# Adding an output bias per partition on GpSimd instead of over a PSUM bank on VectorE, in a four-layer graph network kernel

## The chip, the cores and the metric

The kernel runs on one core of a Trainium2 chip. The metric is the device time of one launch in microseconds (us), the median of three runs of the kernel before: 1053.7 us (1053.43 to 1053.84). The engines are named as the profile names them: PE is TensorE (PEld its weight loads), DVE VectorE, ACT ScalarE, POOL GpSimd, SP the engine whose queue issues most of the transfers.

## The reference, cut to what matters

64 graphs of 128 nodes with 256 features go through four layers, each followed by a layer normalisation of input plus output. Layer 0 is one attention head, layer 1 an attention head over 128 features, layer 2 a graph convolution, layer 3 four attention heads, then a fifth attention and a feed-forward block. The change touches the end of layer 3:

```python
h = jax.nn.elu(_gat_heads(enc_inputs, adj, W_heads, a_heads))
out = _gat_heads(h, adj, W_out[None], a_out[None])[:, 0]
out = jax.nn.elu(out)
ffn = jnp.maximum(out @ w1 + b1, 0.0) @ w2 + b2
y = ffn + out
mu = jnp.mean(y, axis=-1, keepdims=True)
var = jnp.var(y, axis=-1, keepdims=True)
return (y - mu) / jnp.sqrt(var + LN_EPS) * ln_gamma + ln_beta
```

In the kernel `out` is called o, `b2` is fb2, `w1` and `w2` are ff1 and ff2.

## The kernel before, in words

Two graphs make one unit (G = 2), so there are 32 units. Every product that has to be accurate is made from a high and a low part (`_h`, `_l`) of its operands, in the type fp32r; transposes and a few small products are plain fp32. Each of the five engines runs one long program written by hand as a list of steps: a loop over turns t, in which the line `u.main(6, d_ff2)` means "in turn t do the step d_ff2 of unit t - 6". The first number is the lag. `early`, `main` and `late` give the place of a step for units 0 to 3, 4 to 27 and 28 to 31, `at` gives one for all units, `unit(n, ...)` for unit n alone. The order of the lines in each engine's list is the order of the instructions on that engine. Nothing else schedules the work: engines meet by semaphores only.

Steps are named by layer group: `a_` is layer 0, `b_` layers 1 and 2, `c_` the four heads of layer 3, `d_` the output attention and the feed-forward block. Groups a, b, c and d have two PSUM banks each (bank_a0, bank_a1 and so on; the profile leaves the numbers out).

The feed-forward tail is this chain. `d_elu` (DVE, L1670) makes o_s, transposed: features on the partitions, nodes along the free axis. `d_output_high` (ACT, L1282) and `d_output_low` (POOL, L507) split it, `d_ff1` makes ff1 times o, `d_relu` (ACT) adds the first bias per partition. `d_ff2` (PE) accumulates into bank_a0 the product with ff2 and, at L983, four transposes of o_s, which is how "+ out" is done; `d_ff2_low` closes the bank. `d_sum3` (DVE, L1677) adds fb2, spread over all partitions, to the whole 128x512 bank. Then come `statistics` (L1533), `moments`, `d_gamma` (L1684), `d_sum4` (L1696), a second round of statistics, and `d_norm4` on ACT (L1175), and the result is stored.

At the start of the program the attention vectors are needed on all partitions. `spread_row` (L722) does that with a product of a column of ones and one row: 128x512, one row of contraction. Two such spreads serve layers 0 to 2, four the heads (`spread_head`), one the output attention (`spread_out`). `attend` (DVE, L1708) then multiplies a weight by a spread vector and sums, which gives the extra columns of each weight. `spare` (L718) is a product of the identity with itself whose result nobody reads; it fills time in which PE has nothing to do.

## Time and profile before

| | |
|---|---|
| Median of three runs | 1053.7 us |
| Profiled execution, whole | 1054.39 us |
| Its span, first to last instruction | 1052.6 us |
| PE busy | 1026.2 us, 97% |
| ACT busy | 840.3 us, 80% |
| POOL busy | 752.2 us, 71% |
| DVE busy | 738.7 us, 70% |
| Share of PE in the chain that ended last | 94% |
| Mean granted clock of PE | 0.994 |

Durations are from one profiled execution whose own time is 0.69 us above the median. A line of the timeline gives start, duration, engine, line, operation, what is written and read, the shape and the number of instructions in the group; a bracket gives the idle time ahead of it and what ended that. An fp32 product takes two passes and so two records. Matmuls are pipelined, so the durations of neighbours overlap: what a group costs is the difference between its start and the next one's.

### The profile page before, as it was taken

How to read it: one execution, taken by the hardware profiler on the slowest of the kernel's cores; microseconds unless marked ns; L12 is line 12 of the kernel's file. 1: busy time of each engine (PE TensorE's matmuls, PEld its weight loads, DVE VectorE, ACT ScalarE, POOL GpSimd, SP SyncE). 2: the span in 40 equal slices, each digit the busy share in tenths (PEclk: the TensorE clock that was granted, in tenths of full speed). 3: DMA queues.
4: the chain of work that ended last, by engine and by line, in shares of the span. 5: the costliest groups of instructions: out<-in, count | busy, mean ns of one | idle time of the engine just before them, and what ended most of it. 6: DMA issues, size and time to landing. Idle time of an engine off the chain costs nothing.

```text
span 1052.6 us, 24664 instructions
## 1 busy us (share of the span) xinstructions
PE 1026.2 (97%) x8126; PEld 1004.8 (95%) x8126; DVE 738.7 (70%) x3193; ACT 840.3 (80%) x2540; POOL 752.2 (71%) x1011
## 2 busy tenths in 40 slices
PE   7899999999999999999999999999999999999995
PEld 5689999999999999999999999999999999999994
DVE  4786777776777767677776767777676777777643
ACT  2587888888888888888888888888888888888762
POOL 2676778777777777777777777777777777777762
PEclk9899999999999999999999999999999999999998
DMA  6100010011111001111100011110011111000000
GB/s 196 31 21 22 21 31 11 23 31 31 31 32 31 11 22 31 31 32 31 32 8 25 31 32 31 31 31 7 26 31 32 31 31 32 17 15 2 11 12 31
DMA packets 39555, 30.83 MB, mean 29 GB/s; under 512 B 2434, under 2 KB 39426, under 8 KB 39427
## 3 DMA queue, kind: packets, MB, share of 16 engines
q1 hardware_dynamic: 39136, 29.11, 9.3%
q8 instruction: 65, 1.06, 0.4%
q14 instruction: 62, 0.51, 0.2%
q10 hardware_dynamic: 292, 0.15, 0.1%
HBM read 20.86 MB, written 8.39 MB: 28 GB/s over the span
## 4 chain that ended last, share of the span: by engine, by line
PE 94%; DVE 3%; POOL 2%; ACT 1%; issue 1%; ACTq 0%; POOLq 0%; DVEq 0%
PE bank_c L692 28%; PE bank_d L692 24%; PE bank_a L692 20%; PE bank_b L692 7%; PE bank_c L881 3%; PE bank_c L894 2%; PE bank_a L983 1%; PE bank_b L685 1%; PE bank_d L685 1%; PE bank_d L708 1%; PE bank_d L703 1%; PE bank_b L703 1%; PE bank_a L703 1%; PE bank_b L708 1%; PE bank_a L708 1%
## 5 line engine op out<-in xcount | busy, mean ns | idle before, releaser
L496 POOL TENSOR_TENSOR h_l<-h_s,h_h 128x512 fp32r<-128x512 f32 x128 | 163.7, 1290 | 12.6 <-ACT h_h L1267 12.6
L1661 DVE SCALAR_TENSOR_TENSOR h_s<-elu,bank_c 128x512 f32<-128x512 f32 x128 | 87.3, 685 | 71.2 <-POOL elu L517 70.6
L1235 ACT COPY proj<-bank_c 128x344 f32<-128x344 f32 x192 | 86.3, 450 | 63.1 <-PE bank_c L692 61.1
L692 PE MATMUL bank_c<-p_t,proj 128*128 128x128 f32 x1024 | 134.1, 278 | 1.9 <-ACT p_t L1255 1.2
L692 PEld LDWEIGHTS bank_c<-p_t,proj 128*128 128x128 f32 x1024 | 122.2, 191 | 3.9 <-ACT p_t L1255 2.3
L435 POOL TENSOR_TENSOR norm_rstd<-norm_var_eps,half_c 128x2 f32<-128x2 f32 x160 | 110.4, 696 | 8.0
L517 POOL TENSOR_SCALAR elu<-elu 128x512 f32<-128x512 f32 x128 | 78.7, 624 | 43.0 <-ACT elu L1260 42.9
L692 PE MATMUL bank_d<-wo_h,h_h 128*128 128x258 f32 x512 | 104.7, 286 | 0.0
L692 PE MATMUL bank_d<-wo_l,h_h 128*128 128x258 f32 x512 | 102.9, 282 | 0.0
L692 PE MATMUL bank_c<-wh_h,xt_h 128*128 128x344 f32 x384 | 101.6, 345 | 1.0 <-DVE h_s L1661 0.5
L1249 ACT ACTIVATE p<-z,neg_max 128x128 f32<-128x128 f32 x256 | 100.3, 409 | 0.0
L692 PE MATMUL bank_c<-wh_h,xt_l 128*128 128x344 f32 x384 | 91.8, 320 | 0.1
L692 PE MATMUL bank_c<-wh_l,xt_h 128*128 128x344 f32 x384 | 91.4, 319 | 0.0
L1260 ACT ACTIVATE elu<-bank_c 128x512 f32<-128x512 f32 x128 | 75.4, 600 | 18.8 <-PE bank_c L692 18.7
L1546 DVE TENSOR_SCALAR x<-bank_a,norm_moments,norm_rstd 128x256 f32<-128x256 f32 x128 | 63.6, 538 | 36.5 <-POOL norm_rstd L435 36.5
L490 POOL TENSOR_TENSOR p<-p,rsum 128x512 f32<-128x512 f32 x64 | 66.6, 1042 | 31.4 <-DVE rsum L1654 31.0
L1241 ACT ACTIVATE z<-z,proj 128x128 f32<-128x128 f32 x256 | 82.0, 394 | 2.5 <-DVE bank_c L1502 2.4
L1267 ACT CAST h_h<-h_s 128x512 fp32r<-128x512 f32 x128 | 79.6, 628 | 4.2 <-DVE h_s L1661 4.2
L692 PEld LDWEIGHTS bank_d<-wo_h,h_h 128*128 128x128 f32 x512 | 80.9, 189 | 0.0
L692 PEld LDWEIGHTS bank_d<-wo_l,h_h 128*128 128x128 f32 x512 | 79.7, 190 | 0.0
L463 POOL TENSOR_TENSOR x_l<-x,x_h 128x512 fp32r<-128x512 f32 x32 | 41.0, 1281 | 52.0 <-ACT x_h L1211 52.0
L1502 DVE CUSTOM_DVE_ANT_0 z<-bank_c,mask 128x128 f32<-128x128 f32 x256 | 65.9, 314 | 10.6 <-PE bank_c L881 8.3
(193 smaller groups left out, 3304.2 us busy)
## 6 DMA issues: line engine op xcount, KB each, us to landing
xt_s<-x_t_in_dram SPq DMA_DIRECT2D x64, 128.0 KB, 2.2
x<-x_in_dram SPq DMA_DIRECT2D x32, 256.0 KB, 3.2
out_dram<-result SPq DMA_DIRECT2D x32, 256.0 KB, 3.3
wh_stage<-wh_in_dram SPq DMA_DIRECT2D x4, 256.0 KB, 4.8
h_s<-wo_in_dram SPq DMA_DIRECT2D x1, 1024.0 KB, 8.7
p<-w_t_in_dram SPq DMA_DIRECT2D x1, 512.0 KB, 7.2
p_t<-ff_in_dram SPq DMA_DIRECT2D x2, 256.0 KB, 6.7
w_s<-w_in_dram SPq DMA_DIRECT2D x1, 256.0 KB, 2.9
```

The costliest lines, as they stand in the source:

```text
L435: pool.tensor_tensor(norm.rstd[:, :], norm.var_eps[:, :], half_c[:, :], ALU.pow)\
L490: pool.tensor_tensor(p3[:, b, :, :], p3[:, b, :, :], rsum3[:, b, :].unsqueeze(2).to_broadcast([P, H, P]), ALU.mult)\
L496: pool.tensor_tensor(h_l[:, h, :, :, :], h_s[:, h, :, :, :], h_h[:, h, :, :, :].bitcast(F32), ALU.subtract).then_inc(h_lo, 1)
L517: pool.tensor_scalar(elu3[:, h % 2, :], elu3[:, h % 2, :], 1.0, -1.0, ALU.mult, ALU.add)\
L692: last = nc.tensor.matmul(dst, left, right, start=(opens and not adds and k == 0), stop=(closes and k == len(pairs) - 1))
L1235: nc.scalar.copy(proj3[:, b, third * FILL:(third + 1) * FILL], (bank_c1 if k else bank_c0)[:, 0:FILL]).then_inc(head_proj_kept, 1)
L1241: last = nc.scalar.activation(z3[:, b, h, :], z3[:, b, h, :], ACT.Prelu, bias=proj3[:, b, h:h + 1], alpha=SLOPE_L3)
L1249: last = nc.scalar.activation(p3[:, b, h, :], z3[:, b, h, :], ACT.Exp, bias=neg_max3[:, b, h:h + 1], accum_out=sum3[:, b, h:h + 1])
L1260: nc.scalar.activation(elu3[:, h % 2, :], (bank_c0, bank_c1)[h % 2][:, :], ACT.Exp)\
L1267: nc.scalar.copy(h_h[:, h, :, :, :], h_s[:, h, :, :, :]).then_inc(h_hi, 1)
L1502: return nc.vector.tensor_tensor_reduce(z, d, mask[:, :], 1.0, LOWEST, ALU.add, ALU.max, top)
L1661: nc.vector.scalar_tensor_tensor(h_s[:, h, :, :, :].rearrange("p c b n -> p (c b n)"), elu3[:, h % 2, :], 0.0, (bank_c0, bank_c1)[h % 2][: ...
```

## The change

The bias is no longer added to the bank. A copy o_b = o_s + fb2 is made on POOL, with fb2 as one number per partition (o_s is transposed, so a feature is a partition), and the four transposes that go into ff2's bank take o_b instead of o_s. `d_sum3` is gone; `statistics` of norm3 waits for ff2 itself. PE waits for o_b ahead of the first of the transposes. `d_elu`, which overwrites o_s, waits for o_b and for ff1 of the unit before, where it waited for ff2.

```diff
+            def d_output_bias(s):
+                if not s.again:
+                    pool.wait_ge(vec_in, 16 * VECTORS)
+                pool.wait_ge(o_made, s.n)
+                if s.again:
+                    pool.wait_ge(ff2_out, s.before)
+                for c in range(DC):
+                    last = pool.tensor_scalar(o_b[:, c, :], o_s[:, c, :], fb2_c[:, c:c + 1], None, ALU.add)
+                last.then_inc(o_biased, 1)
...
+                    if b == 0:
+                        pe.wait_ge(o_biased, s.n)
                     for c in range(DC):
-                        nc.tensor.matmul(bank_a0[:, b * D + c * P:b * D + (c + 1) * P], o_s[:, c, rows],
+                        nc.tensor.matmul(bank_a0[:, b * D + c * P:b * D + (c + 1) * P], o_b[:, c, rows],
...
             def statistics(s, norm):
-                dve.wait_ge(norm.summed, s.n)
+                dve.wait_ge(ff2_out if norm is norm3 else norm.summed, s.n)
...
             def d_elu(s):
                 dve.wait_ge(elu_low4, s.n)
                 if s.again:
-                    dve.wait_ge(ff2_out, s.before)
+                    dve.wait_ge(o_biased, s.before)
+                    dve.wait_ge(ff1_out, s.before)
...
-            def d_sum3(s):
+            def d_gamma(s):
                 if not s.again:
                     dve.wait_ge(vec_in, 16 * VECTORS)
-                dve.wait_ge(ff2_out, s.n)
-                nc.vector.tensor_tensor(norm3.y[:, :, :], norm3.y[:, :, :],
-                                        fb2_bc[:, :].unsqueeze(1).to_broadcast([P, G, D]), ALU.add)\
-                    .then_inc(norm3.summed, 1)
-
-            def d_gamma(s):
...
-LAST_LAG = 9
+LAST_LAG = 8
...
-                u.at(0, load_heads)
+                u.at(2, load_heads)
+                u.at(1, load_l2)
...
-                u.at(0, spread_head, 0)
-                u.at(1, spread_head, 1)
-                u.at(1, spread_head, 2)
+                u.at(2, spread_head, 0)
+                u.at(2, spread_head, 1)
+                u.at(3, spread_head, 2)
```

The lists of all five engines are written anew with it. Three places of the order matter below.

The first is PE from its first instruction on. `proj,ones` is a spread; `ident` alone is a spare. Before:

```order
L718 MATMUL bank_a<-ident 128x128 x5
L722 MATMUL bank_b<-proj,ones 128x512 x2
L722 MATMUL bank_c<-proj,ones 128x512 x2
L722 MATMUL bank_d<-proj,ones 128x512
L718 MATMUL bank_a<-ident 128x128 x6
L692 MATMUL bank_a<-w_h,xt_h 128x258 x2
...
L703 MATMUL bank_a<-ident,proj 128x128 x2
L718 MATMUL bank_b<-ident 128x128 x9
L708 MATMUL bank_a<-ident,att_p 128x128 x2
L692 MATMUL bank_a<-proj,att_p_t 128x256 x2
L718 MATMUL bank_b<-ident 128x128 x15
```

And PE's first instructions now:

```order
L733 MATMUL bank_a<-ident 128x128 x5
L737 MATMUL bank_b<-proj,ones 128x512 x2
L733 MATMUL bank_a<-ident 128x128
L707 MATMUL bank_a<-w_h,xt_h 128x258 x2
...
L718 MATMUL bank_a<-ident,proj 128x128 x2
L737 MATMUL bank_c<-proj,ones 128x512 x2
L733 MATMUL bank_b<-ident 128x128 x4
L723 MATMUL bank_a<-ident,att_p 128x128 x2
L707 MATMUL bank_a<-proj,att_p_t 128x256 x2
L737 MATMUL bank_d<-proj,ones 128x512 x2
L733 MATMUL bank_b<-ident 128x128 x5
```

Three of the five spreads ahead of unit 0's first projection and five of its six spares left that place; two head spreads now stand behind unit 0's scores, two behind its mix.

The second is POOL in a turn in the middle. Before:

```order
L522 TENSOR_SCALAR elu<-elu 128x512 [waits elu_exp4]
L517 TENSOR_SCALAR elu<-elu 128x512 [waits elu_exp3]
L507 TENSOR_TENSOR o_l<-o_s,o_h 128x512 [waits o_hi]
L517 TENSOR_SCALAR elu<-elu 128x512 [waits elu_exp3]
L435 TENSOR_TENSOR norm_rstd<-norm_var_eps,half_c 128x2 [waits norm4_scaled]
L441 TENSOR_TENSOR norm_shift<-norm_shift,norm_rstd 128x2 [waits norm4_scaled]
L496 TENSOR_TENSOR h_l<-h_s,h_h 128x512 [waits h_hi]
L512 TENSOR_TENSOR relu_l<-relu_s,relu_h 128x512 [waits relu_hi]
L517 TENSOR_SCALAR elu<-elu 128x512 [waits elu_exp3] x2
```

And POOL at the same place now:

```order
L534 TENSOR_SCALAR elu<-elu 128x512 [waits elu_exp4]
L431 TENSOR_TENSOR norm_var_eps<-norm_moments,eps_c 128x2 [waits norm2_averaged]
L437 TENSOR_TENSOR norm_rstd<-norm_var_eps,half_c 128x2 [waits norm2_scaled]
L509 TENSOR_TENSOR o_l<-o_s,o_h 128x512 [waits o_hi]
L529 TENSOR_SCALAR elu<-elu 128x512 [waits elu_exp3] x2
L437 TENSOR_TENSOR norm_rstd<-norm_var_eps,half_c 128x2 [waits norm4_scaled]
L519 TENSOR_SCALAR o_b<-o_s,fb_c 128x256 [waits ff2_out,o_made]
L519 TENSOR_SCALAR o_b<-o_s,fb_c 128x256
L498 TENSOR_TENSOR h_l<-h_s,h_h 128x512 [waits h_hi]
L529 TENSOR_SCALAR elu<-elu 128x512 [waits elu_exp3] x2
L524 TENSOR_TENSOR relu_l<-relu_s,relu_h 128x512 [waits relu_hi]
```

The first head's elu step moved behind o_l; the two bias instructions are new; relu_l moved behind the last two elu steps.

The third is PE near the end, where unit 31's head weights are transposed (`ident,p`). Before:

```order
L703 MATMUL bank_d<-ident,proj 128x128 x2
L692 MATMUL bank_c<-wh_h,xt_h 128x344 x2
...
L718 MATMUL bank_b<-ident 128x128 x8
L708 MATMUL bank_d<-ident,att_p 128x128 x2
L692 MATMUL bank_c<-wh_h,xt_h 128x344 x2
...
L692 MATMUL bank_d<-att_p_t,proj 128x128 x4
L894 MATMUL bank_c<-ident,p 128x128 x8
L718 MATMUL bank_b<-ident 128x128 x2
```

And PE there now:

```order
L718 MATMUL bank_d<-ident,proj 128x128 x2
L707 MATMUL bank_c<-wh_h,xt_h 128x344 x2
...
L909 MATMUL bank_c<-ident,p 128x128 x4
L733 MATMUL bank_b<-ident 128x128 x8
L723 MATMUL bank_d<-ident,att_p 128x128 x2
L707 MATMUL bank_c<-wh_h,xt_h 128x344 x2
...
L707 MATMUL bank_d<-att_p_t,proj 128x128 x4
L909 MATMUL bank_c<-ident,p 128x128 x4
L733 MATMUL bank_b<-ident 128x128 x3
```

Half of the eight transposes moved ahead of the eight spares, and two spares became three.

## Rows read from the trace of the kernel before

**Rows 1.** The page: busy time of each engine, and the chain that ended last.

```profile
PE 1026.2 (97%) x8126; PEld 1004.8 (95%) x8126; DVE 738.7 (70%) x3193; ACT 840.3 (80%) x2540; POOL 752.2 (71%) x1011
PE 94%; DVE 3%; POOL 2%; ACT 1%; issue 1%; ACTq 0%; POOLq 0%; DVEq 0%
```

**Rows 2.** Windows: from:to, length, busy (instructions) per engine, PEclk, DMA, GB/s.

```profile
9.62:12.82 3.20, 3.20 (x16) 3.20 (x16) 0.50 (x4) 0.00 (x0) 0.00 (x0) 1.00 0.64 191
26.47:33.30 6.83, 5.90 (x24) 4.86 (x24) 3.94 (x24) 3.65 (x8) 3.27 (x2) 0.50 0.13 38
213.70:859.00 645.30, 645.30 (x5210) 641.23 (x5209) 468.38 (x2040) 542.44 (x1660) 483.08 (x650) 1.00 0.10 28
```

**Rows 3.** Pieces of the chain: two that repeat each turn, sixteen turns apart.

```profile
336.47 2.83 PE bank_a L692 x24
828.19 2.83 PE bank_a L692 x24
```

**Rows 4.** Timeline of PE, 0 to 29 us.

```profile
1.76 2.50 PE L718 MATMUL bank_a<-ident 128*128 128x128 f32 x10 [1.76 <-POOL ident L673]
7.78 1.91 PE L722 MATMUL bank_d<-proj,ones 1*128 1x512 f32 x2
9.62 2.93 PE L718 MATMUL bank_a<-ident 128*128 128x128 f32 x12
12.20 0.77 PE L692 MATMUL bank_a<-w_h,xt_h 128*128 128x258 f32 x2
13.05 0.41 PE L692 MATMUL bank_a<-w_l,xt_h 128*128 128x258 f32 x2
13.29 0.40 PE L692 MATMUL bank_a<-w_h,xt_h 128*128 128x258 f32 x2
14.64 0.43 PE L703 MATMUL bank_a<-ident,proj 128*128 128x128 f32 x2 [0.46 <-ACT proj L1191]
18.70 0.38 PE L708 MATMUL bank_a<-ident,att_p 128*128 128x128 f32 x2
20.51 3.51 PE L718 MATMUL bank_b<-ident 128*128 128x128 f32 x30
25.09 0.66 PE L685 MATMUL bank_b<-ident,x 128*128 128x128 f32 x4 [1.07 <-DVE x L1546]
26.92 2.10 PE L692 MATMUL bank_b<-w_s,xt_s 128*128 128x130 f32 x8
```

**Rows 5.** Timeline of ACT and DVE at the start.

```profile
17.35 0.20 ACT L1163 ACTIVATION_READ_ACCUMULATOR att_p<-bank_a,att_neg_max 128x1 f32 x1
8.01 0.16 DVE L1922 TENSOR_TENSOR w_l<-w_s,w_h 128x4 fp32r<-128x4 f32 x1 [0.26 <-ACT w_h L1311]
```

**Rows 6.** Groups by form, POOL and DVE: busy us, mean ns.

```profile
L517 POOL TENSOR_SCALAR elu<-elu 128x512 f32<-128x512 f32 x128 | 78.7, 624 | 43.0 <-ACT elu L1260 42.9
L458 POOL TENSOR_TENSOR rsum<-att_rsum,has_neighbour 128x2 f32<-128x2 f32 x32 | 6.3, 196 | 18.4 <-DVE att_rsum L1527 18.3
L1677 DVE TENSOR_TENSOR bank_a<-bank_a,fb_bc 128x512 f32<-128x512 f32 x32 | 22.0, 688 | 7.1 <-PE bank_a L692 7.1
```

**Rows 7.** Timeline of one turn in the middle, 528 to 537 us.

```profile
530.24 1.30 POOL L507 TENSOR_TENSOR o_l<-o_s,o_h 128x512 fp32r<-128x512 f32 x1
532.75 1.05 PE L692 MATMUL bank_c<-p_t,proj 128*128 128x128 f32 x8
535.88 0.38 PE L983 MATMUL bank_a<-ident,o_s 128*128 128x128 f32 x2
```

**Rows 8.** Timeline of the last two units.

```profile
986.79 2.05 PE L692 MATMUL bank_c<-p_t,proj 128*128 128x128 f32 x16 [0.78 <-ACT p_t L1255]
1009.71 0.44 PE L708 MATMUL bank_d<-ident,att_p 128*128 128x128 f32 x2 [0.49 <-POOL att_p L501]
1042.45 0.70 DVE L1677 TENSOR_TENSOR bank_a<-bank_a,fb_bc 128x512 f32<-128x512 f32 x1 [6.63 <-PE bank_a L692]
1043.19 0.76 DVE L1533 BATCH_NORM_STATS2 norm_stats<-bank_a 128x6 f32<-128x256 f32 x2
```

More of the change, by code:

```diff
@@ L579, in turn @@
[L579 to L590 removed]
+                u.main(5, c_elu_less, 3)
@@ L1030, in turn @@
+                u.main(6, d_turn)
+                u.unit(30, 6, spare, 8, bank_b0)
+                u.unit(31, 6, spare, 13, bank_b0)
+                u.late(6, d_turn)
+                u.late(3, b_transpose)
+                u.early(4, b_conv_project_low, 1)
+                u.early(6, d_turn)
+                u.main(3, b_transpose)
                 u.late(5, c_project, 5)
-                u.unit(0, 3, spare, 15, bank_b1, L1_READ)
+                u.at(3, spread_head, 2)
+                u.at(3, spread_head, 3)
@@ L1046, in turn @@
+                u.early(3, b_project)
+                u.late(5, c_mix, 1)
+                u.late(3, b_scores)
+                u.main(5, c_mix, 1)
+                u.unit(31, 6, spare, 11, bank_b0)
+                u.late(6, d_ff1)
                 u.early(5, c_mix, 0)
-                u.late(5, c_turn, 0)
-                u.late(3, b_project)
+                u.main(3, b_scores)
+                u.early(5, c_mix, 1)
+                u.main(2, a_project)
                 u.early(3, b_scores)
-                u.late(5, c_turn, 1)
@@ L1094, in turn @@
-                u.early(4, c_project, 0)
-                u.early(3, b_mix)
-                u.main(4, c_project, 0)
-                u.early(5, d_project, 0)
-                u.late(2, a_turn)
+                u.late(2, a_scores)
+                u.main(5, c_mix, 3)
+                u.at(4, c_transpose)
+                u.early(6, d_ff2)
+                u.unit(31, 6, spare, 7, bank_b0)
+                u.late(6, d_ff2)
+                u.late(3, b_mix)
+                u.early(2, a_scores)
+                u.at(2, spread_head, 0)
@@ L1108, in turn @@
+                u.early(5, d_project, 0)
+                u.main(4, c_project, 2)
+                u.main(4, c_scores, 1)
+                u.unit(0, 2, spare, 4, bank_b1, L1_READ)
+                u.early(2, a_turn)
                 u.main(5, d_project_low, 0)
+                u.early(4, c_project, 2)
+                u.early(4, c_scores, 1)
                 u.early(5, d_project_low, 0)
-                u.main(2, a_turn)
-                u.main(4, c_project, 2)
-                u.late(4, c_project, 2)
@@ L1811, in turn @@
-                u.late(3, b_statistics)
-                u.late(6, d_sum3)
-                u.early(5, c_elu, 3)
-                u.main(2, neg_max, att0)
-                u.late(4, c_top, 0)
-                u.late(2, invert, att0)
-                u.late(3, b_moments)
-                u.early(6, d_sum3)
-                u.late(6, statistics, norm3)
+                u.at(5, c_elu, 3)
+                u.main(6, statistics, norm3)
+                u.main(3, b_sum)
+                u.late(2, neg_max, att0)
@@ L1820, in turn @@
+                u.late(3, b_sum)
+                u.early(6, statistics, norm3)
+                u.main(6, moments, norm3)
+                u.late(3, b_statistics)
+                u.early(2, neg, att0)
+                u.early(6, moments, norm3)
+                u.early(3, b_second_statistics)
+                u.late(4, c_top, 0)
+                u.early(2, neg_max, att0)
+                u.main(3, b_statistics)
                 u.early(3, b_sum)
-                u.early(6, statistics, norm3)
@@ L1827, in turn @@
                 u.main(4, c_top, 0)
+                u.main(2, invert, att0)
+                u.late(3, b_moments)
+                u.early(3, b_moments)
+                u.late(6, statistics, norm3)
+                u.main(4, c_neg, 0)
+                u.main(6, d_gamma)
+                u.late(2, invert, att0)
                 u.late(4, c_neg, 0)
-                u.early(6, moments, norm3)
+                u.main(4, c_neg_max, 0)
+                u.early(4, c_top, 0)
+                u.early(4, c_neg, 0)
@@ L1898, in turn @@
-                u.late(5, invert, att4)
-                u.early(4, c_invert, 1)
-                u.early(3, b_conv_sum)
-                u.early(3, statistics, norm2)
-                u.late(4, c_invert, 0)
                 u.late(2, a_norm)
```

753 lines of the change are left out of this document (363 added, 390 removed).

## The prediction

> **What bounds the kernel now.** I read the page first: PE is busy 97% of the span and makes up 94% of the chain that ended last, with no other engine over 80% [rows 1]. The windows say where the other 3% lies. From 213.70 to 859 us PE is busy in every one of 645.30 us [rows 2], and the chain repeats every (828.19 - 336.47) / 16 = 30.73 us [rows 3]. 32 units of 30.73 us are 983.4 us; the remaining 1052.6 - 983.4 = 69.2 us are start and end. So a change of DVE's or POOL's load is worth nothing in the middle unless it makes PE wait there, and what can be won lies in the 69.2 us. At the start they are a relay of unit 0 and unit 1 through all engines, with spares and spreads in PE's gaps and a stretch at half clock; at the end a last relay of unit 31 from its final products to the stored result.
>
> **The middle of the run: 0.** The change leaves PE's products as they were: four transposes of o_b for four of o_s. DVE loses 688 ns per unit [rows 6], 22.0 us over the run, which is worth nothing there, since DVE was at 70%. POOL gains two 128x256 TENSOR_SCALAR. The trace has that operation at 128x512 with 624 ns and the smallest POOL operations (128x2) with 196 ns [rows 6]; one of 128x256 lies between them, so two cost 0.39 to 1.25 us. I take the middle of the line between the two, 0.41 us each, 0.82 us a unit and 26 us over the run. That lifts POOL from 752 to 778 us of about 1050, or 74%.
>
> The trace shows a bias-like addition on DVE at 688 ns for 128x512, reading PSUM, and POOL's two-input 128x512 operation at 1.30 us [rows 6, 7]. The Trainium skill, GPSIMD Engine Reference, section 3.1 (Elementwise — side-by-side cycle accounting), says to keep elementwise work on DVE since POOL needs about 2.6 cycles per element for two inputs against one on DVE; by that rule the move would be a loss of some 0.6 us of engine time a unit. The trace agrees for two inputs, but the row for one input plus a constant is 624 ns, so the loss is 0.13 us of engine time, and by either number it is time of an engine that is not the bound.
>
> Is the cover real? The transposes of o_s begin at 535.88 [rows 7]. The new order puts o_l, two elu steps (0.62 each), one norm step (0.69) and then the bias on POOL. o_l began at 530.24; even so late, 530.24 + 1.30 + 1.24 + 0.69 + 0.82 = 534.3, which is 1.6 us ahead of the transposes. Behind the bias stand h_l, two elu steps and relu_l; relu_l is needed for the low product of ff2, which now stands behind another head projection, and my count leaves it some 0.7 us. The tightest place is the elu step of head 0, which moved behind o_l. PE needs its result when it starts the mix of heads 2 (at 532.75 [rows 7]). o_h now precedes the head's exponential on ACT, so o_l can begin some 0.9 us earlier than 530.24, at about 529.35; elu ends at 531.3, DVE has 0.4 us of other work and 0.6 us of its own: 532.3, or 0.45 us early. I take 0 us for the middle, with 0 to 6 us as its bounds: a gain is excluded because PE has no idle time there.
>
> **The end: -1.5 us.** The last unit's relay loses `d_sum3` whole: PE's last product ends, DVE adds at 1042.45, and the statistics begin at 1043.19 [rows 8]. They can now begin at 1042.45, so 0.74 us come off, and nothing else fills them. The bias of that unit stands on POOL between o_s and o_l, where POOL waited for o_h anyway; if POOL's 0.82 us outlast that wait by 0.1 us, the number is 0.6. I take -0.7. Before it, PE waits in units 30 and 31 for p_t (0.78) and for att_p (0.49) [rows 8]. The new order puts half of the head transposes ahead: four cost 0.44 us, fill the 0.49 us wait and leave only the other half ahead of the p_t copy. I count 0.44 there and 0.3 to 0.4 for the shorter wait behind: -0.8, between 0 (another wait follows at once) and -1.3 (both waits vanish).
>
> **The start: -2 + 0.5 = -1.5 us.** Unit 0's first projection starts at 12.20 [rows 4]. The last of its operands, w_l, is ready at 8.01 + 0.16 = 8.17 [rows 5]. It is late because PE spends the time from the end of the first spares (1.76 + 2.50) to 9.62 on five spreads, the last of them from 7.78, and then six spares [rows 4]. In the new order the two spreads of bank_b end at about 7.8, where bank_d's began, one spare ends at 8.2, and the projection starts 4.0 us earlier. How much arrives depends on PE's clock. The twelve passes of the spares from 9.62 to 12.20 take 0.215 us each, the thirty from 20.51 take 0.117: the first is the rate of 1.2 GHz, the second that of 2.4 GHz, though the window's column says 1.00 for both [rows 2, 4]. So here the durations are to be read and not that column. PE was busy without a break from 1.76 and became fast only between 12.20 and 13.05 (from 13.05 a pair of products takes 0.24 us), some 3 us after the one-row spreads had given way to full tiles. It was slow again from 26.47 to 33.30 (0.50 in the row), behind the 1.07 us wait for x and one spread [rows 2, 4].
>
> With all of the start at 1.2 GHz: projection 8.2 to 10.9, scores at 11.4 (the 0.46 us copy between them [rows 4]), two spreads of 9.62 - 7.78 = 1.8 us at most, to about 15.2, four spares of 0.43 us to 16.9. The exponentials need 17.55 - 14.64 = 2.9 us from the scores [rows 4, 5] and are ready at 14.3, so PE itself is late. The transposes of the weights come at 16.9 (18.70 before). Before, the mix had ended 1.8 us behind them, at 20.51; slow, its four records take 0.9 us more, so it ends at 19.6, and x comes 25.09 - 20.51 = 4.6 us later, at 24.1, but PE has two spreads and five spares (5.6 us) until 25.1. Before it was 25.09. Three more spares put layer 1's projection at 27.0; before it was 26.92 [rows 4]. In that case the whole 4 us are eaten: 0.
>
> With 2.4 GHz from about 12.8 us on, as before, PE is in time everywhere and the weights' transposes come at 15.0, 3.7 us earlier; if the slow stretch from 26.47 then also goes, layer 1's projection (its eight records, 2.10 us slow, take half of that fast) and unit 1's layer 0 projection (six pairs, 0.24 us each fast and up to twice that slow) give 1.1 us each: -5.9.
>
> I take a value between them. The stretch of full tiles that begins at 15.2 (spares, transposes, mix) lasts to 19.5 with one wait of 0.5; I expect the rise at its end. Then the next two spreads and spares are fast, x is not held up (24.1, -1.0), and unit 1's projection is reached in a fast stretch or warms earlier, another -1.0. That gives -2.0, with 0 and -5.9 as its ends.
>
> Against it go two costs. On POOL a ff_l split of 1.3 us and a wo_l split of 2.2 us now stand ahead of unit 0's head probabilities, and on DVE a 1.4 us group of `attend` stands between the two conv_l of unit 0. Both reach PE by my count of the starts with 0.2 to 0.5 us, while x_l, now ahead of wh_l, is 0.4 us earlier. Net +0.5, between 0 and +1.2. The changed order of the first loads (w2 ahead of the head weights) delays the latter by about 2 us, and they are read at 19 us and later: 0.
>
> **Sum.** Against its own time of 1054.39 us: 0 - 0.7 - 0.8 - 2.0 + 0.5 = -3.0, so 1051.4; the profiled execution stood 0.69 us above the median, so the median goes from 1053.7 to 1050.7 us.
>
> **The rivals.**
>
> *The clock stays low through unit 0.* For it: PE was busy for 11 us before it became fast, with the spreads in the middle of them, and the change takes 17 of the spares around unit 0 away or puts one-row spreads in their place. Against it: the full tiles from 15.2 to 19.5. The start then gives 0 + 0.5, the end -1.5: 1052.7, no change that can be told.
>
> *The clock is high for all of the start.* For it: PE is now busier with real work between 8.2 and 11. The profile shows the rise some 3 us into full tiles, and here 8.2 - 0.4 to 10.9, 3.1 us of them, stand before the first wait. The Trainium skill, TensorE: Matmul & The Clock Gate, section "What's actually happening", has it that the default is throttled and that activity releases the throttle; by that rule PE, busy from 1.76 on, would be fast before unit 0 is projected. The trace agrees only in part: PE was busy through the spreads and stayed slow. The time in this case: -5.9 + 0.5 - 1.5 = -6.9, 1046.8.
>
> *POOL becomes late in the middle, and the kernel is slower.* The place is the elu step of head 0 behind o_l. The margin I count is 0.45 us. If o_h comes late on ACT, or POOL is still in the norm steps ahead of o_l, PE waits at the mix of heads 2 in each of the 24 middle units. It decides from 0.45 us on; 0.25 us beyond it cost 24 x 0.25 = 6.0 us, and with the -3.0 above the time is 1056.7. For it: POOL's list has 0.8 us more and o_l ahead of elu. Against it: POOL idles 43.0 us in all just before these steps [rows 6], 1.3 us a unit.
>
> *The bias doesn't leave the last relay,* because PE waits for o_b instead. o_b needs 0.82 us from o_s, ff2's transposes come 5 us later; I give it nothing of its own.
>
> **How the numbers follow.** A measurement of this kernel can tell about 0.2%, 2.1 us, from no change: the bounds are 1051.6 and 1055.8. Chances: the forecast (1049 to 1052) 0.45, the low clock (1052 to 1053.5) 0.27, the high clock (1045.5 to 1049) 0.15, POOL late 0.13. Faster by more than 2.1 us: 0.40 of the 0.45, and the 0.15: 0.55. Slower by more than 2.1 us: 0.10 of the last case. The rest, 0.35, is within. The range leaves out half of the high clock's case and half of the slow one: 1047.0 to 1055.0.
>
> **What the profile of the changed kernel would show.** The middle: a period of 30.73 us and PE busy in the whole of the stretch, no wait on o_b or on h_s. The end: the statistics of norm3 stand directly behind PE's last product, and the 0.78 us wait on p_t in unit 30 is shorter. The start: the first projection at 8.2, and the start of unit 0's b_transpose between 21.4 and 25.1, which measures the clock's part; a window around 26 to 33 us at 0.50 would speak for the low clock. I am wrong if the period is not 30.73, or if the start of the full stretch shifts by more than the clock explains. In particular the bias alone would then be worth its 0.7 us and the rest of the difference would come from the order.

## The result, and the profile after

The changed kernel takes 1063.4 us, median of six runs (1060.17 to 1065.19); the kernel before took 1053.9 us beside it (1053.43 to 1056.29). The ratio is 1.0082, 95% interval 1.0064 to 1.0101: slower by 0.8%, where 1050.7 (range 1047.0 to 1055.0) was forecast. The profiled execution took 1065.19 us.

The page of the changed kernel, beside [rows 1]:

```profile
PE 1035.4 (97%) x8098; PEld 1007.7 (95%) x8098; DVE 741.6 (70%) x3161; ACT 843.8 (79%) x2540; POOL 808.9 (76%) x1075
PE 89%; POOL 4%; DVE 4%; issue 1%; ACT 1%; ACTq 0%; POOLq 0%; DVEq 0%
```

Its groups by form on POOL (busy us, mean ns, then idle time ahead), beside [rows 6]:

```profile
L529 POOL TENSOR_SCALAR elu<-elu 128x512 f32<-128x512 f32 x128 | 78.2, 623 | 7.9 <-ACT elu L1276 7.6
L519 POOL TENSOR_SCALAR o_b<-o_s,fb_c 128x256 f32<-128x256 f32 x64 | 59.1, 932 | 2.0 <-DVE o_s L1689 2.0
L509 POOL TENSOR_TENSOR o_l<-o_s,o_h 128x512 fp32r<-128x512 f32 x32 | 41.0, 1281 | 15.1 <-ACT o_h L1298 15.1
L503 POOL TENSOR_TENSOR att_p<-att_p,att_rsum 128x256 f32<-128x256 f32 x32 | 19.7, 615 | 30.4 <-DVE att_rsum L1545 30.4
```

POOL gained 56.7 us, and the bias is the cause: one of its two instructions takes 932 ns for 256 elements per partition, where the elu step takes 623 ns for 512. The shape is not what makes it dear: an operation of 128x256 with two inputs, `att_p`, takes 615 ns. A unit pays 1.86 us instead of the forecast 0.82. PE's share of the chain fell from 94% to 89%, POOL's rose from 2% to 4%. DVE is busy for 741.6 us, 2.9 more than before, although its additions of 22.0 us are gone; e2 below, which has the new order and the additions, stands at 760.7, so this is the order's.

Where in the run it counts is best seen with one mark per unit. I take the start of the first transpose into ff2's bank (o_s before, o_b after) and the differences of these starts; each column is us, and the column "31 to end" is from unit 31's mark to the end of the last instruction. The rows of the experiments are told of below.

| profiled execution | unit 0 at | 0 to 3 | 3 to 5 | 5 to 27 | 27 to 31 | 31 to end | span |
|---|---|---|---|---|---|---|---|
| before | 105.41 | 92.39 | 61.47 | 676.59 | 105.01 | 11.70 | 1052.6 |
| after | 105.40 | 92.57 | 62.78 | 678.18 | 113.50 | 10.97 | 1063.4 |
| e1 bias behind elu, late units | 105.27 | 92.57 | 62.70 | 677.40 | 109.62 | 10.95 | 1058.5 |
| e5 as e1, relu_l ahead of h_l | 103.05 | 92.56 | 62.77 | 678.24 | 106.47 | 10.97 | 1054.1 |
| e2 order alone | 105.33 | 92.51 | 61.91 | 676.13 | 105.96 | 11.69 | 1053.5 |
| e11 order, copy made, unused | 105.55 | 92.63 | 62.72 | 677.89 | 112.65 | 11.70 | 1063.1 |
| e4 0.62 us on POOL | 105.29 | 92.56 | 62.00 | 677.20 | 105.29 | 10.96 | 1053.3 |
| e12 1.04 us on POOL | 103.04 | 92.62 | 62.01 | 677.39 | 106.71 | 10.95 | 1052.7 |
| e6 the two on DVE | 103.99 | 92.57 | 61.99 | 677.37 | 105.48 | 10.96 | 1052.4 |
| e9 waits filled | 102.62 | 92.56 | 62.77 | 678.27 | 111.43 | 10.97 | 1058.6 |

After against before: -0.01, +0.18, +1.31, +1.59, +8.49 and -0.73, in all +10.8. 8.49 of them lie in the last four units. First POOL's timeline in unit 29 of the changed kernel:

```profile
992.61 1.84 POOL L519 TENSOR_SCALAR o_b<-o_s,fb_c 128x256 f32<-128x256 f32 x2 [0.16 <-DVE o_s L1689]
994.42 1.26 POOL L509 TENSOR_TENSOR o_l<-o_s,o_h 128x512 fp32r<-128x512 f32 x1
```

PE's timeline in units 29 and 31:

```profile
995.73 0.74 PE L707 MATMUL bank_d<-o_l,ff_h 128*128 128x256 f32 x4 [0.97 <-POOL o_l L509]
997.05 3.68 PE L707 MATMUL bank_c<-p_t,proj 128*128 128x128 f32 x16 [0.58 <-DVE h_s L1679]
...
1048.21 1.12 PE L707 MATMUL bank_d<-o_l,ff_h 128*128 128x256 f32 x4 [1.32 <-POOL o_l L509]
1049.13 2.98 PE L733 MATMUL bank_b<-ident 128*128 128x128 f32 x14
```

And windows over these places, two of 6 us and two of 3.3 us inside them (from:to, length, busy and instructions of PE, PEld, DVE, ACT, POOL, then PEclk, DMA, GB/s):

```profile
996.00:1002.00 6.00, 5.42 (x33) 5.22 (x33) 2.23 (x4) 3.26 (x7) 4.31 (x7) 0.72 0.00 0
1047.00:1053.00 6.00, 4.79 (x27) 4.79 (x28) 0.00 (x0) 1.46 (x3) 3.44 (x6) 0.72 0.00 0
997.20:1000.50 3.30, 3.30 (x16) 3.30 (x17) 0.74 (x2) 2.29 (x5) 1.98 (x3) 0.50 0.00 0
1048.40:1051.70 3.30, 3.30 (x17) 3.30 (x17) 0.00 (x0) 1.46 (x3) 0.82 (x2) 0.50 0.00 0
```

The lists put o_b ahead of o_l in units 28 to 31. o_l begins when o_b is done, not when o_h is there, and PE waits for it about 1 us in each of these units (0.93, 0.97, 0.99 and 1.32 us). Then something follows that no wait shows: 16 products of p_t take 3.68 us, where 16 take 2.05 before [rows 8], and 14 records of spares take 2.98 us, 0.21 us from start to start, as the slow spares of [rows 4]. That is the rate of 1.2 GHz: the granted clock is 0.50 in the two short windows, so it fell to half behind the waits. At half clock PE counts as busy, so this part stands in PE's 1035.4 us (1026.2 before) and in no list of idle time.

The wait of 0.58 us for h_s in the lines above, and an equal one in unit 28, are not POOL's new step. e4 (told of below) has PE's list of the changed kernel and a cheap step on POOL, no wait for o_l in units 28 to 30, and the same waits for h_s. PE in e4, unit 29:

```profile
990.72 0.70 PE L705 MATMUL bank_d<-o_l,ff_h 128*128 128x256 f32 x4
992.00 2.05 PE L705 MATMUL bank_c<-p_t,proj 128*128 128x128 f32 x16 [0.57 <-DVE h_s L1677]
```

e4 also lets the loss be taken apart, since each product of PE can be laid beside its own in e4 and the distance between the two starts followed. From unit 27's mark to unit 31's it grows by 8.2 us (113.50 against 105.29). At the four products of o_l it grows by 1.09, 1.13, 1.14 and 1.15 us, 4.5 in all; over the two stretches at half clock by 1.4 and 1.3 us, 2.7 in all. Another 0.8 come just behind unit 27's mark, where PE waits for xt_l. PE there, in the changed kernel:

```profile
941.14 0.58 PE L707 MATMUL bank_c<-wh_h,xt_l 128*128 128x344 f32 x2 [0.51 <-DVE xt_l L1648]
```

DVE there:

```profile
938.85 0.69 DVE L1679 SCALAR_TENSOR_TENSOR h_s<-elu,bank_c 128x512 f32<-128x512 f32 x1 [2.97 <-POOL elu L529]
...
940.40 0.69 DVE L1648 TENSOR_TENSOR xt_l<-bank_d,xt_h 128x512 fp32r<-128x512 f32 x1
```

DVE makes xt_l late because it had waited for an elu step of POOL. The last 0.2 us are spread over the units.

### The profile page after: what moved, and what is told of

The parts are those of the page before. It is cut to its first block, busy times and chain, and to the rows that moved or that the text cites. A ratio compares the mean times of both kernels' runs of the same rounds, so it can differ in the third digit from the quotient of the medians.

```text
span 1063.4 us, 24673 instructions
## 1 busy us (share of the span) xinstructions
PE 1035.4 (97%) x8098; PEld 1007.7 (95%) x8098; DVE 741.6 (70%) x3161; ACT 843.8 (79%) x2540; POOL 808.9 (76%) x1075
## 4 chain that ended last, share of the span: by engine, by line
PE 89%; POOL 4%; DVE 4%; issue 1%; ACT 1%; ACTq 0%; POOLq 0%; DVEq 0%
PE bank_c L707 27%; PE bank_d L707 23%; PE bank_a L707 19%; PE bank_b L707 7%; PE bank_c L896 3%; PE bank_c L909 2%; PE bank_b L700 1%; PE bank_a L1000 1%; PE bank_d L700 1%; POOL o_b L519 1%; PE bank_d L718 1%; PE bank_b L718 1%; PE bank_a L723 1%; PE bank_a L718 1%; PE bank_b L723 1%
## 5 line engine op out<-in xcount | busy, mean ns | idle before, releaser
L431 POOL TENSOR_TENSOR norm_var_eps<-norm_moments,eps_c 128x2 f32<-128x2 f32 x160 | 31.5, 198 | 83.8 <-DVE norm_moments L1558 64.5
L1551 DVE BATCH_NORM_STATS2 norm_stats<-bank_a 128x6 f32<-128x256 f32 x192 | 73.1, 423 | 19.4 <-PE bank_a L707 18.0
L707 PE MATMUL bank_d<-wo_h,h_l 128*128 128x258 f32 x512 | 78.1, 296 | 0.0
```

What stands on the lines that cost most here:

```text
L707: last = nc.tensor.matmul(dst, left, right, start=(opens and not adds and k == 0), stop=(closes and k == len(pairs) - 1))
L1551: last = nc.vector.bn_stats(norm.stats[:, b, :], norm.y[:, b, :])
```

## The experiments

All runs of a group stand beside their own runs of the kernel before (medians 1054.3, 1053.9, 1054.6 and 1054.4 us in the four groups); the ratio is the one to read. The kernel before scatters by itself between 1051.5 and 1058 us; the section on the start says what is known of it.

### What POOL's step costs at this place

e1, behind the elu steps in the late units:

```diff
-                u.late(5, d_output_bias)
                 u.late(5, d_output_low)
...
                 u.late(4, c_elu_less, 1)
+                u.late(5, d_output_bias)
```

> Edit: in POOL's list for units 28 to 31 the step of the bias moves behind o_l and the elu steps of heads 0 and 1; nothing else. In the changed kernel PE waited 0.93, 0.97, 0.99 and 1.32 us for o_l in these four units (4.2 us), 0.58 us twice for h_s behind it, and the granted clock fell to half behind the waits of units 29 and 31. Theory 1 (the bias is 1.84 us long instead of 0.82 and stands ahead of o_l in the last four units): the waits on o_l go, with them the two stretches at half clock, and the time falls by 6 to 8 us from 1063.4 to 1056 (1055 to 1058); the runs also scatter less than the 5 us of the changed kernel. Theory 2 (the new order of PE's own list is what costs, the waits only move): less than 3 us are won, 1061 or more.

Measured: 1058.28 us, ratio 1.0041 (1.0027 to 1.0055). By the medians 5.1 us were won, by the ratios 4.3; both fall short of the 7 expected. The waits on o_l are gone but for 0.17 us in unit 31, and the clock stays up; but the next step had no room either. PE in unit 28 of e1:

```profile
970.69 0.74 PE L707 MATMUL bank_a<-ff_h,relu_l 128*128 128x256 f32 x4 [0.88 <-POOL relu_l L524]
```

And POOL there:

```profile
965.56 1.86 POOL L519 TENSOR_SCALAR o_b<-o_s,fb_c 128x256 f32<-128x256 f32 x2
967.37 1.29 POOL L498 TENSOR_TENSOR h_l<-h_s,h_h 128x512 fp32r<-128x512 f32 x1
968.62 0.63 POOL L529 TENSOR_SCALAR elu<-elu 128x512 f32<-128x512 f32 x1
969.20 0.21 POOL L443 TENSOR_TENSOR norm_shift<-norm_shift,norm_rstd 128x2 f32<-128x2 f32 x1
969.35 1.28 POOL L524 TENSOR_TENSOR relu_l<-relu_s,relu_h 128x512 fp32r<-128x512 f32 x1
```

The wait moved from o_l to relu_l: 0.88, 0.96 and 0.96 us in units 28 to 30. Both theories had missed this.

e5, e1's list with h_l of head 0 behind relu_l:

```diff
-                u.late(4, c_head_low, 0)
...
                 u.late(6, d_relu_low)
                 u.late(5, c_elu_less, 3)
+                u.late(5, c_head_low, 0)
```

> Edit: as the run with the bias behind o_l and the elu steps (1058.3 us), and in units 28 to 31 POOL also makes h_l of head 0 behind relu_l instead of ahead of it. In that run PE waited 0.88, 0.96 and 0.96 us for relu_l in units 28 to 30. Theory 1 (POOL has 1.84 us too much between o_s and relu_l, and h_l of head 0 is the one step there that isn't needed soon): the three waits go, 1055.5 (1054.5 to 1056.5), about 1 us above the order alone (1054.8) for the early and middle units. Theory 2 (POOL's total is the bound of a unit, another wait takes their place on the next step, h_l or elu of head 3): 1057.5 or more.

Measured: 1056.93 us, ratio 1.0043 (1.0028 to 1.0057), between the two bounds named. Its runs go from 1056.01 to 1061.61 us, and the ratio can't tell it from e1. The trace does: 27 to 31 takes 106.47 us against 109.62, the waits on relu_l and the one on xt_l behind unit 27's mark are gone, and one of 0.91 us on h_l has come in unit 31. So of the 8.5 us lost in the tail 7.0, the falls of the clock included, are a matter of where 1.86 us of POOL work stand among its neighbours.

e2, the order alone, and e11, the same with a copy that nobody reads:

```diff
-                        nc.tensor.matmul(..., o_b[:, c, rows],
+                        nc.tensor.matmul(..., o_s[:, c, rows],
...
-                u.main(5, d_output_bias)      (e11 keeps these on POOL)
...
+                u.main(6, d_sum3)
                 u.main(6, statistics, norm3)
```

> Edit: the lists of all five engines as in the changed kernel, but the bias as before: no bias step on POOL, four transposes of o_s, and the 0.70 us addition on VectorE ahead of norm3's statistics. Theory 1: the tail's 8.5 us loss between ff2 of units 27 and 31 goes nearly whole; what stays is what the trace shows ahead of it, +0.2 at unit 3, +1.3 to unit 5 and 22 units of 0.08 = 1.7, against a gain of up to 0.8 at the end from c_turn: 1056.5 (1055.5 to 1058). Theory 2 (the order of the lists is the loss): 1062 or more, 0.7 above the changed kernel.

> Edit: the lists of the changed kernel with the old bias (transposes of o_s, addition on VectorE); POOL also makes o_b at the changed kernel's places, and nothing reads it. Compared with the order alone (1054.8 us) it adds POOL's two instructions and nothing else. Theory 1 (what costs is POOL's time of 1.84 us a unit, above all ahead of o_l): the whole loss is there, and the last relay's 0.7 us on top, 1063.5 (1062 to 1065). Theory 2 (what costs is what waits for o_b, PE at ff2 and VectorE at o_s): near the order alone, 1055 to 1057.

Measured: e2 1054.84 us, ratio 1.0005 (0.9993 to 1.0017); e11 1064.98 us, ratio 1.0084 (1.0066 to 1.0103). The order alone is no loss that can be measured, and less of one than I expected; POOL's two instructions, read by nobody, bring all of it back. PE's wait for o_b is innocent, since e11 has none: the loss is POOL's time. (`d_elu` still waits for o_b in e11, so that this one wait is not told apart.)

e4, e12 and e6, the same step at other prices; e4 makes a plain copy and leaves the bias out of the result:

```diff
-                for c in range(DC):
-                    last = pool.tensor_scalar(o_b[:, c, :], o_s[:, c, :], fb2_c[:, c:c + 1], None, ALU.add)
# e4
+                pool.tensor_scalar(o_b[:, :, :], o_s[:, :, :], 1.0, 0.0, ALU.mult, ALU.add)
# e12
+                pool.tensor_tensor(o_b[:, :, :], o_s[:, :, :],
+                                   fb2_c[:, :].unsqueeze(2).to_broadcast([P, DC, G * P]), ALU.add)
# e6, in VectorE's list behind c_elu 1
+                    last = nc.vector.tensor_scalar(o_b[:, c, :], o_s[:, c, :], fb2_c[:, c:c + 1], None, ALU.add)
```

> Edit: the changed kernel, but o_b is made in one TENSOR_SCALAR of 128x512 with the two constants 1.0 and 0.0 in the instruction (the bias itself is left out of the result), 0.62 us instead of 1.84, at the same place ahead of o_l. Theory 1 (the price of the two instructions with a number per partition is the cause): o_l comes 1.2 us earlier, the waits of about 1 us on it go, 1056 (1055 to 1058). Theory 2 (the place and the added waits are the cause, whatever the step costs): 1061 or more.

> Edit: the changed kernel, but o_b is one TENSOR_TENSOR of 128x512 on POOL with the bias read as a second input, repeated along the free axis; nothing left out. POOL's other additions of that size take 1.29 us. Theory 1 (the time follows the price of the step: 0.62 us gave 1054.2, 1.84 us 1063.4; o_l has 0.8 us of room before PE waits by about the surplus): 1.29 us gives 1057.5 (1056 to 1059.5). Theory 2 (a repeated operand is slow on POOL, as a number per partition was): the step takes 1.8 us or more and the time is that of the changed kernel, 1063.

> Edit: the changed kernel, but the same two instructions of 128x256 with a number per partition are issued on VectorE, behind the elu step of head 1, and the bias step on POOL is gone. Theory 1 (it is POOL's price for this instruction that costs, not the form o_b): VectorE needs less for both than for the old addition (0.70 us, which read PSUM), the time is that of the order alone without the addition's 0.7 us in the last relay: 1054.1 (1053.3 to 1055). Theory 2 (the wait of PE on o_b and the later release of o_s cost too): 1056 or more.

Measured: e4 1054.23 us, 1.0006 (0.9994 to 1.0017); e12 1056.43 us, 1.0013 (1.0003 to 1.0023); e6 1055.41 us, 1.0016 (1.0006 to 1.0026). e4 came out below the 1055 to 1058 expected, e12 inside its range though its step was cheaper than assumed (1.04 us for 1.29), and e6 between its two theories. The group of e4:

```profile
L518 POOL TENSOR_SCALAR o_b<-o_s 128x512 f32<-128x512 f32 x32 | 19.9, 623 | 1.9 <-DVE o_s L1687 1.6
```

That of e12:

```profile
L518 POOL TENSOR_TENSOR o_b<-o_s,fb_c 128x512 f32<-128x512 f32 x32 | 33.4, 1045 | 1.9 <-DVE o_s L1688 1.6
```

And that of e6:

```profile
L1686 DVE TENSOR_SCALAR o_b<-o_s,fb_c 128x256 f32<-128x256 f32 x64 | 23.7, 412 | 0.0
```

With one number in the instruction the whole 128x512 costs 0.62 us, with the bias as a repeated second input 1.04, with the number per partition 1.86 in two. The stretch from 27 to 31 takes 105.29, 106.71 and 113.50 us for these prices at the same place; PE's waits on o_l are 0.17 us once (as before the change), 0.15, 0.19 and 0.50, and 0.93, 0.97, 0.99 and 1.32 us. In units 29 and 30 that makes 1.04 - 0.17 or 1.86 - 0.98, about 0.9 us of room for both prices. One line of code for another (e12) takes away 0.7 of the 0.8% that the change cost, with the same result of the computation.

### What the waits do to the clock

e9, spares while PE waits for o_l in units 29 and 31:

```diff
+                u.unit(29, 6, spare, 7, bank_b0)
+                u.unit(31, 6, spare, 10, bank_b0)
                 u.late(6, d_ff1_low)
```

> Edit: the changed kernel, with 7 spares (unit 29) and 10 spares (unit 31) ahead of the low product of ff1, where PE waited 0.97 and 1.32 us for o_l in the changed kernel; nothing is taken away. Theory 1 (the waits themselves cost 4.2 us, and behind those of units 29 and 31 the clock falls to half for about 3 us each, which costs some 2 us more): with PE kept busy the clock stays up there, the waits stay as they are, and the time falls by 1.5 to 2.5 us, 1061.5; the runs scatter less. Theory 2 (the falls of the clock come by chance at this point, whatever PE does there): 1063.4 or, as the spares can push o_l's product back, more.

Measured: 1062.02 us, ratio 1.0067 (1.0049 to 1.0085), which does not tell 1.4 us from nothing. The trace says more. PE in unit 29 of e9:

```profile
991.90 1.72 PE L733 MATMUL bank_b<-ident 128*128 128x128 f32 x14
993.38 0.72 PE L707 MATMUL bank_d<-o_l,ff_h 128*128 128x256 f32 x4
994.36 2.06 PE L707 MATMUL bank_c<-p_t,proj 128*128 128x128 f32 x16 [0.26 <-DVE h_s L1681]
```

And e9's windows at the places of the two above:

```profile
993.39:999.39 6.00, 5.74 (x47) 5.34 (x46) 3.27 (x5) 3.95 (x8) 5.44 (x9) 1.00 0.00 0
1042.00:1048.00 6.00, 5.89 (x53) 5.73 (x52) 0.00 (x0) 1.46 (x3) 3.26 (x5) 1.00 0.02 3
```

o_l comes no earlier, and the spares push its product back: in unit 29 it starts 0.39 us behind the end of o_l, in the changed kernel 0.05. Yet the p_t products take 2.06 us for 16, the clock is 1.00 in both windows, and 27 to 31 takes 111.43 us where the changed kernel took 113.50. These 2.1 us, the size that theory 1 had given, are what is left of the 2.7 us that the two falls cost beside e4.

That the spares kept the clock up is likely and not shown. PE waited 0.88 to 1.32 us at one stroke fourteen times in the last units of the traces of the changed kernel, e1, e5, e9 and e11, and a fall followed three times: twice in the changed kernel, once in e11 (in unit 31; there 27 to 31 took 112.65 us), never in e1, e5 or behind e9's two unfilled waits. No trace without such a wait has a fall between 42 us and the end of PE's work. So a wait of this size makes a fall possible and not certain, which may be a part of the scatter of the changed kernel's runs, and one execution of e9 without a fall can be chance. The Trainium skill, TensorE: Matmul & The Clock Gate, section "What's actually happening", states that the count of slow products at a kernel's start varies between runs of one kernel with the phase of the activity monitor. The traces agree in so far as equal code meets a stretch at half clock in one execution and not in another; the phase itself no trace here shows.

### The start

The marks of unit 0 lie between 102.6 and 105.6 us over all profiled executions, and differ by as much among kernels with equal lists there. e3 (below) has the lists of before up to unit 31 and was profiled at 102.76. A window of e3:

```profile
27.00:33.00 6.00, 4.33 (x32) 3.46 (x32) 4.53 (x30) 4.73 (x15) 2.91 (x3) 1.00 0.15 44
```

The same window of the kernel before:

```profile
27.00:33.00 6.00, 5.29 (x22) 4.69 (x22) 3.41 (x22) 2.82 (x7) 2.73 (x2) 0.50 0.15 44
```

PE has the same instructions in both, 32 records of PE against 22 in six microseconds, 2.65 us at unit 0's mark. Much of the scatter of the kernel before goes with this clock. In its 109 runs beside the experiments the time goes against the mean granted clock: 13 runs at 0.997 took 1051.49 to 1052.33 us, 64 at 0.995 took 1053.57 to 1054.84, and 14 at 0.990 to 0.993 took 1055.06 to 1057.95. It is not all of it, as five runs at 0.998 took 1053.33 to 1053.44.

In the ten profiled executions with the new lists, unit 0 came between 102.62 and 103.99 five times and between 105.27 and 105.55 five times. The first projection starts at 8.34 us in the changed kernel against 12.20 in [rows 4], yet the earliest mark with the new lists (102.62, e9) is only 0.14 us ahead of the earliest with the old ones (102.76, e3). e3's clock stayed at 1.00 from 12.53 us on and e9's was at 0.50 for some 10 us of its first 28, so what the head start is worth at a full clock stays open: no run here shows it.

e8 puts 4 more spares where PE waits for x; e14 also 6 where it waits for deg_b:

```diff
-                u.unit(0, 3, spare, 15, bank_b1, L1_READ)
+                u.unit(0, 3, spare, 19, bank_b1, L1_READ)
...
+                u.unit(0, 2, spare, 6, bank_a0[:, 384:512])      (e14)
                 u.unit(0, 2, spare, 9, bank_b1, L1_READ)
```

> Edit: the kernel before with 19 spares instead of 15 ahead of unit 0's transposes of x, where PE waits 1.07 us for x. In one execution with the lists of before the granted clock stayed at 1.00 through 24 to 33 us and ff2 of unit 0 came at 102.76 us; in the others it fell to 0.50 there and ff2 came at 105.41. Theory 1 (the wait for x and the one-row spread behind it let the clock fall, and which executions escape is chance): filled with 0.94 us of spares the fall goes more often or always, and the median falls by up to 2.65 us: 1051.7 to 1053. Theory 2 (the one-row spread alone, or the longer idle places before it, decide): no change, 1054.3.

> Edit: the kernel before with only the two groups of spares of the best run so far (6 where PE waits 1.55 us for deg_b, 4 where it waits 1.07 us for x), the bias as before in all units. Theory 1 (the spares keep the clock up in unit 0, the bias of unit 31 gave 0.7 us): 1053.1, and no runs above 1054. Theory 2 (the spares give nothing, the gain was the last relay's and chance): 1054.0 or more with the scatter of the kernel before.

Measured: e8 1053.32 us, ratio 0.9995 (0.9984 to 1.0005); e14 1053.21 us, ratio 0.9987 (0.9978 to 0.9996), its 11 runs from 1052.45 to 1053.51, where the 27 of before beside it went from 1051.61 to 1057.15. With two filled waits the runs spread over 1.1 us instead of 5.5, and the longest and the shortest times of before are both missing. One filled wait can't be told from none.

### What was to be won

e3, the bias as o_b in unit 31 alone (on POOL behind o_l), and e7, for all units on VectorE, both with the lists of before:

```diff
+                    summand = o_b if s.last else o_s
...
                 u.late(5, d_output_low)
+                u.unit(31, 5, d_output_bias)
```

> Edit: the kernel before, with its own lists; in unit 31 alone the bias is made as o_b on POOL behind o_l, the transposes take o_b, and the addition on VectorE is left out; units 0 to 30 as before. It measures the one gain of the change that the trace of before promised. Theory 1: the addition's 0.74 us leave the last relay and nothing takes their place, 1053.2 (0.5 to 0.8 below the kernel before). Theory 2: the 1.84 us of POOL work behind o_l hold up relu_l or ff2's transposes, and nothing is won: 1053.9 or more.

> Edit: the kernel before with its own lists, the bias as o_b on VectorE behind the elu step of head 1 for all units, and the old addition left out. Theory 1: 0.7 us less in the last relay and nothing else: 1053.4 in these runs, where the kernel before stands at 1054.3 (0.6 to 1.0 below it). Theory 2: VectorE's added step ahead of the head transposes' copies delays heads 2 and 3 and PE waits in the middle, 1055 or more.

Measured: e3 1053.41 us, ratio 0.9991 (0.9980 to 1.0003); e7 1053.08 us, ratio 0.9996 (0.9988 to 1.0005). Neither interval excludes no change. The stretch from unit 31's mark to the end does better: 11.00 and 10.97 us against 11.70 in the kernel before, 10.97 in the changed one. The statistics follow PE's last product at once (DVE in the changed kernel, to be read with [rows 8]):

```profile
1054.01 0.76 DVE L1551 BATCH_NORM_STATS2 norm_stats<-bank_a 128x6 f32<-128x256 f32 x2 [9.03 <-PE bank_a L707]
```

e10 joins e3 and the spares of e14:

> Edit: the kernel before with its lists; the bias as o_b on POOL in unit 31 alone; 6 spares in an unread part of a bank where PE waits 1.55 us for deg_b in unit 0, and 4 more where it waits 1.07 us for x. Theory 1 (0.7 us of the last relay, and a start in which PE idles less and so is at half clock less often): 1051.5 to 1053, the start's 2.65 us won in more of the executions. Theory 2 (spares do not keep the clock at the start): the last relay's 0.7 us only, 1053.3.

Measured: 1052.43 us, ratio 0.9976 (0.9967 to 0.9984), 12 runs from 1051.32 to 1052.82. This version beats both kernels: 2.2 us under the kernel before by the medians of its group, of which 0.7 are the last relay's, as its mark shows (11.00); the rest, 1.5, is near the 1.2 that e14 won at the start alone. The spares shorten the wait for deg_b. PE in the kernel before:

```profile
16.62 2.25 PE L718 MATMUL bank_b<-ident 128*128 128x128 f32 x18 [1.55 <-DVE deg_b L1752]
```

And PE in e10:

```profile
15.46 1.50 PE L729 MATMUL bank_a<-ident 128*128 128x128 f32 x12
17.17 2.25 PE L729 MATMUL bank_b<-ident 128*128 128x128 f32 x18 [0.21 <-DVE deg_b L1769]
```

### The middle's remainder

The period, from 16 units between the marks of units 8 and 24, is 30.73 us before and 30.81 after (and in e5 and e9), 30.73 in e2, and 30.79 to 30.80 in e4, e6, e11 and e12. So the order is not it, and POOL's price is at most a small part. I asked whether the room that o_b takes in SBUF is:

```diff
         o_s = sb("o_s", [P, DC, G * P])
+        o_b = sb("o_b", [P, DC, G * P])
```

> Edit: the order alone (lists of the changed kernel, old bias, 1054.8 us, period 30.73 us), with the buffer o_b allocated behind o_s and never written or read. Theory 1 (where the later buffers lie in SBUF sets a part of the period): 30.79 us as in the runs that have o_b with these lists, whichever engine makes it, so about 1.3 us more than the order alone. Theory 2 (the instructions on o_b set it): 30.73 us and no change.

> Edit: the kernel before, with the buffer o_b allocated behind o_s and never written or read. Theory 1 (place of the buffers): the period is 30.75 us as in the runs with o_b and the old lists, against 30.72 to 30.73 without it. Theory 2 (the instructions): 30.73 us.

Measured: e13 1054.20 us, ratio 1.0003 (0.9990 to 1.0015), period 30.73; e15 1054.28 us, ratio 1.0002 (0.9993 to 1.0011), period 30.76. With the new lists the room does nothing, and that theory falls. With the old lists the period goes from 30.72 to 30.76 over e3, e7, e8, e10, e14 and e15, and e14, which has no o_b, has 30.76: 0.04 us a unit is the scatter here. Some 0.06 us a unit with the new lists and any instruction that makes o_b stays open, 1.1 to 1.3 us over the run. e1, which has the same list for the middle, had 30.77, so part of it may be that scatter.

## Why the prediction was wrong, point by point

- **The price of the bias, 0.82 us a unit (bounds 0.39 to 1.25): 1.86 measured.** This is the step that failed first: e4 and e12, with a step of 0.62 or 1.04 us at the same place, lose next to nothing (ratios 1.0006 and 1.0013). I took the elu step's form for the operation's, and reckoned with the number of elements alone. The elu step has its two numbers in the instruction; this one reads a number per partition from SBUF, and no row of the trace before shows that on POOL. It lay outside both bounds, since both rows were of cheap forms. The two-input operation at 1.30 us for 128x512 stood in [rows 7] and was weighed only beside the rule; taken as the upper bound for each of the two instructions it would have given 2.6 us and a range that holds the truth.
- **The place: "if POOL's 0.82 us outlast that wait by 0.1 us, the number is 0.6".** The mechanism was named, for unit 31 only, as a matter of 0.1 us. The same list serves units 28 to 31. e4, e12 and the changed kernel give the curve: some 0.9 us of room, then about 1 us of wait a unit. Beside e4 that is 4.5 us at o_l, 2.7 us for the clock, 0.8 at xt_l and 0.2 spread; with the 0.28 us that e4 itself stands above the kernel before it makes +8.5, where -0.8 stood. The fall of the clock was no term of the sum.
- **The middle, 0 (0 to +6): +1.3 in units 3 to 5 and +1.6 in 5 to 27.** In the first, 0.44 are the order's (e2), 0.8 POOL's price above 1.04 us (e12 against the changed kernel). In the second the order alone is 0.46 us faster than before (e2), 1.1 to 1.3 are the remainder that stayed open (e4, e12 against e2), and the last 0.8 are open: the changed kernel has them at a price of 1.86 us, but e1, with the same list and price there, took 677.40. The period that repeats in the chain is 30.81 us, (830.64 - 337.67) / 16, for 30.73 in [rows 3]:

```profile
337.67 2.83 PE bank_a L707 x24
...
830.64 2.83 PE bank_a L707 x24
```

- The elu step of head 0, which the forecast held to be the tightest place, never made PE wait in the middle for more than 0.1 us. The rival "POOL late in the middle" had the right engine and the right sign, in the wrong place and a quarter of the size.
- **The end, -0.7 for the addition: right.** Every kernel that has o_b in unit 31 takes 10.95 to 11.00 us from its mark to the end, every one with the addition 11.68 to 11.71.
- **The end, -0.8 for c_turn: not there.** In e2 the wait for att_p is gone and that for p_t 0.68 us instead of 0.78, but the waits for h_s grew from 0.32 and 0.25 to 0.57 and 0.56, and 27 to 31 takes 0.95 us more than before (0.28 in e4). My reading, which no run isolates, is that work moved ahead of a wait was paid for where it had filled another.
- **The start, -1.5: 0 in the profiled execution, and not one number.** The low-clock rival's bookkeeping fits it (b_transpose at 25.50 for my 25.1; two of its sums are 0.1 us short, as 19.6 + 4.6 is 24.2 and 19.6 + 5.6 is 25.2). What I did not see is that the clock of the first 40 us differs from execution to execution, with the old lists as with the new: the five early marks of the new lists, 1.4 to 2.8 us ahead of the 105.41 of before, would have seemed to bear out my -2.0, and the old lists reach 102.76 as well. If one of them had been the profiled execution, it would have been luck. One profiled execution could not have shown it; the spread of the 109 runs of the kernel before and the marks of e3 and e9 did. The two costs of +0.5 were not measured one by one.
- **The row of the rule.** The prediction cited the Trainium skill, GPSIMD Engine Reference, section 3.1, that elementwise work belongs on VectorE, and set it aside with 0.13 us of engine time. The rows now say 1.86 us on POOL against 0.82 on VectorE (412 ns each on average in e6, 348 in the median). The same section puts the cost down to the number of inputs read through one port, with 2.6 cycles for two; here a repeated second input took 1045 ns for 512 elements, less than the 1281 of a full one, and the one-input form with a number per partition 932 ns for 256. On that form the measurement decides: it is the dearest of the three.

## What to carry to other kernels

A cost taken from a neighbouring row holds only for the same form of operand: a constant in the instruction, a number per partition and a repeated input are three prices, and on GpSimd they differ here by a factor of three. Where one step is put ahead of another on an engine with little load, look not at the load but at the room of the step behind it, in every part of the program that shares the list; here 0.9 us of room were overdrawn by 1 us in four units, and their stretch lost 8.5 us. A short idle time of TensorE can cost twice, once as itself (4.5 us here) and once as a fallen clock (2.7 us here); in the one trace where two such times were filled with idle products the clock stayed up. And a gain at the start of a kernel has to be read from many executions, not from one profile.

## What the runs showed of the hardware that was not expected

- POOL: TENSOR_SCALAR with two constants 623 ns for 128x512; with a number per partition 932 ns for 128x256; TENSOR_TENSOR with a repeated operand 1045 ns for 128x512, with a full one 1281 to 1290.
- The granted clock fell to 0.50 behind PE's idle times of 0.97 and 0.58 us within 2 us (unit 29) and of 1.32 us (unit 31), after it had been 1.00 for 966 us. Equal waits in e11 were followed by a fall at one of the two places, those of 0.88 to 0.96 us in e1 and e5 by none.
- Two kernels whose PE does the same in unit 0 (the one before and e3) differ there by 6.83 us at half clock in one execution and none from 12.53 us on in the other, worth 2.65 us of 1054. Medians of a few runs on either side can be apart by up to 0.25% through that alone, an estimate from 2.65 of 1054 us.
